# Two stages without GpSimd's drain at their end, and one product group moved within TensorE's step

**Profile.** How to read it: one execution, slowest core, us unless ns; L and a number is a source line. 1 busy time by engine, 2 the same in 40 slices (tenths; PEclk the granted TensorE clock), 3 DMA queues, 4 the chain that set the end, 5 groups by cost and what they waited for, 6 DMA issues and landing times. The chain is left out here.

```text
span 3097.4 us, 56330 instructions
## 1 busy us (share of the span) xinstructions
PE 2912.3 (94%) x15383; PEld 2374.2 (77%) x15414; DVE 2318.9 (75%) x4671; ACT 2079.2 (67%) x4266; POOL 1410.8 (46%) x1793
## 2 busy tenths in 40 slices
PE   7889997897999999899999899999999999899988
PEld 5677775776888877678888688888888888688855
DVE  6689998765777568767776299999999999734387
ACT  4489996413666556566666588888888888633366
POOL 4323002321000084367687377777777777442132
PEclk9999998998999999999999999999999999999999
DMA  6997763227888596545456532332322322195510
GB/s 217 290 222 181 166 168 95 65 89 248 267 281 266 166 296 207 153 132 170 142 171 188 160 99 72 100 96 76 100 87 85 99 81 92 40 321 184 180 40 35
DMA packets 402271, 474.31 MB, mean 153 GB/s; under 512 B 52212, under 2 KB 267156, under 8 KB 402100
## 3 DMA queue, kind: packets, MB, share of 16 engines
q1 hardware_dynamic: 389140, 419.72, 44.8%
q0 software_dynamic: 12960, 52.61, 5.0%
HBM read 304.30 MB, written 167.92 MB: 152 GB/s over the span
## 5 line engine op out<-in xcount | busy, mean ns | idle before, releaser
L2873 POOL TENSOR_SCALAR h_probs<-h_exp,h_rowsum_inv 128x512 f32<-128x512 f32 x512 | 355.6, 695 | 275.8 <-PE h_pT L2721 259.9
L2801 DVE TENSOR_REDUCE h_neg_max<-h_scores 128x1 f32<-128x512 f32 x512 | 349.5, 683 | 141.0 <-PE h_scores L2713 140.8
L2763 ACT ACTIVATE h_exp<-h_scores,h_neg_max 128x512 f32<-128x512 f32 x512 | 355.3, 694 | 108.7 <-DVE h_neg_max L2801 100.2
L2814 DVE TENSOR_TENSOR h_probsT_lo<-h_pT,h_probsT_hi 128x512 fp32r<-128x512 f32 x512 | 348.6, 681 | 0.0
L2721 PEld LDWEIGHTS h_pT<-ident,h_probs 128*128 128x128 f32 x2048 | 253.6, 140 | 70.6 <-POOL h_probs L2873 1.8
L2721 PE MATMUL h_pT<-ident,h_probs 128*128 128x128 f32 x2048 | 306.7, 272 | 0.9 <-POOL h_probs L2873 0.8
L2772 ACT CAST h_probsT_hi<-h_pT 128x512 fp32r<-128x512 f32 x512 | 300.6, 587 | 0.9 <-PE h_pT L2721 0.9
L2995 PE MATMUL k_acc<-k_w_hi,k_cat 128*128 128x512 f32 x512 | 201.5, 394 | 12.8 <-POOL k_w_lo L3114 10.6
L2736 PE MATMUL h_pO<-h_probsT_hi,n_lo 128*128 128x512 f32 x512 | 203.3, 397 | 0.0
L2996 PE MATMUL k_acc<-k_w_lo,k_cat 128*128 128x512 f32 x512 | 200.7, 392 | 0.0
L930 ACT ACTIVATE b_probs<-b_scores,b_neg_max 128x512 f32<-128x512 f32 x256 | 184.2, 720 | 5.8 <-DVE b_neg_max L957 5.8
(11 more groups left out here) (475 smaller groups left out, 9015.1 us busy)
## 6 DMA issues: line engine op xcount, KB each, us to landing
e_w_raw<-in_w SPq DMA_DIRECT2D x24, 1792.0 KB, 8.1
lnT<-g_out SPq DMA_DIRECT2D x160, 256.0 KB, 2.3
n_raw<-lnT SPq DMA_DIRECT2D x64, 512.0 KB, 5.1
e_w_raw<-in_w SPq DMA_DIRECT2D x24, 896.0 KB, 10.1
n_raw<-lnT SPq DMA_DIRECT2D x64, 256.0 KB, 5.2
n_raw<-v SPq DMA_DIRECT2D x64, 256.0 KB, 5.5
cat<-h_cat SPq DMA_DIRECT2D x128, 128.0 KB, 1.8
k_cat<-cat SPq DMA_DIRECT2D x128, 128.0 KB, 4.8
```

Of the source, the lines that this page charges most:

```text
L2763: nc.scalar.activation(Pr[:, r % 4], pS[r % 2][:], ACT.Exp, bias=nmax[:, r % 4:r % 4 + 1], accum_out=rsum[:, r % 4:r % 4 + 1]).then_inc(ex ...
L2801: v.tensor_reduce(nmax[:, r % 4:r % 4 + 1], pS[r % 2][:], axis=AX, op=ALU.max, negate=True).then_inc(nmax_done.sem, 1)
L2814: v.tensor_tensor(PTl[:, br * HPG + h, :, bass.ts(q, P)], pT[r % 4][:], PTh[:, br * HPG + h, :, bass.ts(q, P)], ALU.subtract).then_inc(lo_ ...
L2873: nc.gpsimd.tensor_scalar(Pn[:, r % 4], Pr[:, r % 4], rinv[:, r % 4:r % 4 + 1], 1.0, ALU.mult, ALU.mult).then_inc(norm_done.sem, 1)
```

**Old kernel.**

| | before |
|---|---|
| time, median of 3 runs (lowest to highest) | 3102.93 us (3097.58 to 3103.12) |
| the profiled execution's own time | 3099.14 us |
| its span | 3097.4 us |
| mean granted clock of TensorE | 0.978 |
| PE busy | 2912.3 us (94%) |
| DVE busy | 2318.9 us (75%) |
| ACT busy | 2079.2 us (67%) |
| POOL busy | 1410.8 us (46%) |

**Computes.**

```python
o = jnp.einsum('bhnm,bmhd->bnhd', attn, v).reshape(B, N, C)
x = x + jnp.tanh(g_xattn[0]) * (_qdq(o) @ _qdq(wp).T + bp)    # first output projection
xf = _layernorm(x, axis=-1).reshape(T, dim)
scores = jax.nn.softmax((xf @ gate_w).astype(jnp.float32), axis=-1)   # router
_, sel = jax.lax.top_k(scores + expert_bias[None, :], TOPK)
...
out = jax.nn.silu(xf @ sw1) * (xf @ sw3) @ sw2                # shared expert
out = out.at[token_idx].add(routed_out)
```

**Change tried.** The block of `l0_attention` and that of `combine_norm` are opened with GpSimd's drain left out of their end. In TensorE's step of `l0_output`, `project(s-1)` stands behind `h_transpose(s-3)` and `route(s-4)` instead of ahead of them. The other engines' lists are the same.

```diff
-    def block(self):
-        return self.ctx.enter_context(self.nc.Block())
+    def block(self, drain_pool=True):
+        return self.ctx.enter_context(self.nc.Block(no_gpsimd_drain=not drain_pool))
...
-        block = m.block()
+        block = m.block(drain_pool=False)
...
             for s in range(FILL + 10):
-                if 0 <= s - 1 < NT:
-                    project(s - 1)
                 if 0 <= s - 3 < NT:
                     h_transpose(s - 3)
                 if 0 <= s - 4 < NT:
                     route(s - 4)
+                if 0 <= s - 1 < NT:
+                    project(s - 1)
                 u = unit_at(s)
...
-        block = m.block()
+        block = m.block(drain_pool=False)
```

**Estimate beforehand.** TensorE together with VectorE was taken to set the pace, through a chain between units. Pairs 7.5 us plus about 1 for the first step, 8.5 less 1.8 for the drain, gave about 6.5 more: 3109 us, range 3101 to 3114.

**Outcome.** The edit cost 0.71% of the run time.

| | before | changed |
|---|---|---|
| time, median of 4 runs each (lowest to highest) | 3100.26 us (3096.17 to 3103.12) | 3124.01 us (3117.37 to 3128.11) |
| the profiled execution's own time | 3099.14 us | 3117.37 us |
| its span | 3097.4 us | 3115.7 us |
| mean granted clock of TensorE | 0.978 | 0.973 |
| PE busy | 2912.3 us | 2932.1 us |

The changed kernel is slower: the ratio is 1.0071, with a 95% interval of 1.0058 to 1.0085, which is 18 to 26 us. One stage carries it. `l0_output` grew by 24.5 us; the other stages differ by up to 3 us in either direction between the two profiled executions, and those ahead of the meeting near 508 us, which the change does not touch, ended 4.1 us earlier here.

A forecast was written before the change was run, and what follows sets the result against it.

The forecast's parts named there:

- The drains: At the two meetings: leaving out the first drain gains at most 1.8 us, the second, which hides, 0 to 0.3.
- How the order acts on the waits: Between units: filling TensorE's 0.78 us idle gains nothing; VectorE's 3.16 us still follow, and the second projection, about 0.9 us, is exposed.
- The cost of a pair: Two steps between shared-expert units: each pair grows by about 1.2 us, 7.5 us for the six ahead of a unit.
- The start of the stage: In `l0_output`, the step before the first unit adds about 1 us.
- The way to the other side: VectorE catches up within units, pairs shrink by 0.8 us twice each; with both drains 3091 us; faster by over 0.2%: 0.07.

**Why the prediction was wrong.**

The forecast was 3109 us, in a range of 3101 to 3114, 6.5 us more than the 3102.93 us that the kernel before had taken until then; measured were 3124.01 against 3100.26 us, 24 us more by the medians, and 18 to 26 by the interval of the ratio. The direction was right and the size was not.

**The main cause of the outcome.** Two steps of `l0_output` lie between two units of the shared expert. The transposes of the second step may only write their bank once VectorE's `h_lo` of the tile before has read it, and `h_lo` stands on VectorE behind the residual that needs the first step's projection. Before, the second step's projection stood in that wait. The change takes it out and puts it behind, so TensorE stands still for 2.96 us in each pair (3.18 in the last), and at that wait its granted clock falls from 2.4 to 1.2 GHz for 3.4 or 6.8 us. The stage, from its first transposes to the next stage's first gate product, takes 253.0 us in place of 228.5. With products on the identity matrix put into the wait, which leave its end where it was, the clock stayed at 1.00 in all pairs but the first and the stage took 239.3 us: 13.7 us of the 24.5 are the clock's, 10.8 are the order's and what goes with it. With VectorE's `h_lo` put ahead of the residual, so that the wait shrinks, the same order of TensorE took 232.9 us.

**The drains: right.** The forecast gave the first drain at most 1.8 us and the second 0 to 0.3. GpSimd's idle time at the first meeting fell from 3.31 to 1.59 us, 1.72 us, because GpSimd was the last to work there; at the second, where it had been idle, the gap stayed (1.54 and 1.58 us). With the drains alone left out the kernel took 3101.33 us against 3104.69, a ratio of 0.999 (0.998 to 1.000).

**How the order acts on the waits: right.** The forecast said that filling TensorE's waits for ScalarE gains nothing, as the second step waits for VectorE's 3.16 us, and that the second projection then stands exposed. The trace shows it: the waits for ScalarE fell from 15.8 to 1.6 us and the waits for `h_lo` rose from 2.0 to 23.6.

**The cost of a pair: the step that failed.** The forecast let each of the six pairs ahead of a unit grow by about 1.2 us, 7.5 us in all, priced at full clock. They grew by 19.4 us, from 83.2 to 102.6. With the wait filled they took 90.5 us, 7.3 more than before, near the forecast's 7.5, and a part of that was still the low clock in the first pair; the other 12.1 us are the low clock, for which the sum had no term. Single pairs in the later part say the same: 14.82 us before, 17.89 changed, 15.90 with the wait filled, so 1.08 us are the order's own and 1.99 the clock's. Merging small waits into one large one was counted as idle time only, though the trace of before already showed a stretch of this very stage at a clock of 0.50 where TensorE was busy for 4.39 of 7.00 us (513.0 to 520.0 us). The unit behind the wait, 24 dense products and more, pays for it.

**The start of the stage: too small.** The forecast gave the step before the first unit 1 us; from the stage's start to the first unit it grew by 3.6 us (22.37 to 25.94). There two such waits, 2.91 and 2.76 us, stand in steps with no unit between, and most of the products beside them run at the low clock, as they did before. With the waits of the later steps filled but these left, this part took 26.3 us, so it is part of the 10.8.

**The way to the other side.** The forecast's rival, that VectorE catches up and the pairs shrink to a time of 3091 us, did not happen in any run with the new order. With `h_lo` put first the pairs at full clock shrank by only 0.15 us, to 14.67, and the kernel took 3106.18 us, ratio 1.0006: there VectorE waits 2.18 us for ScalarE's cast.

**What stays open.** The sizes of the stage come from a single profiled execution of each kernel. With the order alone changed the stage grew by 26.2 us, a little above the 14 to 24 us of the timed ratio. With the wait filled it grew by 10.8 us, where the timed ratio and the 1.7 us of the drain together allow 5 to 11. In one set of timed runs the kernel with the wait filled took 3111.1 us and the one with the order alone 3124.48; less the drain's 1.7, that is 11.7 us for the clock, beside the 13.7 of the profiles. So the split is good to 2 or 3 us. What makes the clock fall at one wait and not at another was not isolated: with the projection moved in the even steps alone it fell in some pairs and not in others, and behind the same wait of 1.95 us, in the sixth pair, it fell in the kernel with the drains alone left out (at 615.9 us, 1.9 us behind the wait) and not in the kernel before, where the wait ended at 617.7 us and the clock stayed at 1.00 until 630.6 us.

**What to carry to other kernels.**

Before filling an engine's idle time, ask what the next work behind it waits for: a wait filled upstream of a chain through another engine only moves down, and work that used to hide in that chain's shadow comes out of it. On TensorE, price a long wait by more than its idle time: here a wait of 2.96 us in a pair cost 1.08 us through the order and 1.99 us more through the dense work that ran at the half clock. Leaving out GpSimd's drain gained 1.72 us at the meeting where GpSimd itself worked last and nothing at the one where it had been idle; there was one of each kind.

**What the runs showed of the hardware.**

When the clock falls differs from pair to pair. In the pair of the changed kernel shown above it is 1.00 through 3 us of idle time and through 1.4 us of work after it, and then 0.51 for 3.4 us of dense work. At the last wait of the same kernel, of 3.18 us up to 633.63, it fell within the idle time:

```profile
630.50:632.20 1.70, 0.00 (x0) 0.00 (x0) 1.63 (x3) 0.29 (x2) 0.00 (x0) 1.00 0.00 0
632.40:633.60 1.20, 0.00 (x0) 0.00 (x0) 1.17 (x4) 0.00 (x0) 0.52 (x2) 0.50 0.00 0
```

With the projection moved in the odd steps alone it fell behind a wait of 1.72 us (up to 1.95) in every pair:

```profile
578.80:580.90 2.10, 0.40 (x6) 0.24 (x6) 2.03 (x5) 1.13 (x3) 0.53 (x2) 1.00 0.00 0
580.92:582.20 1.28, 1.28 (x13) 1.28 (x14) 1.28 (x3) 0.65 (x1) 1.18 (x3) 1.00 0.00 0
582.30:586.30 4.00, 4.00 (x14) 3.22 (x12) 3.79 (x9) 1.09 (x4) 0.45 (x1) 0.57 0.54 170
```

The arrangement of before, with waits of 0.78 us (or 1.0) ahead of each projection and work between them, stayed at 1.00 in the stretch from 541 to 627 us. Of the six kernels with some or all of the projections moved, only the one whose wait was filled stayed at 1.00 through its later pairs. Its added products on the identity matrix are 38 of 128 columns in 2.29 us, and it was faster than the kernel without them: 3111.1 us beside 3124.48 for the order alone, which keeps the drains, worth 1.7 us of the difference.
